# Scan stream of a conv-attention hybrid: D times x moved from diagonal matmuls to VectorE, and the steps reordered

### What is the reference?

```
xbc = silu(conv(xbc)); xh, Bm, Cm = split(xbc)           # 4 taps, 256 + 64 + 64 channels
dt  = softplus(dt + dt_bias); A = -exp(A_log)
y   = _ssd(xh, dt, A, Bm, Cm) + xh * D[None, None, :, None]   # 4 heads of 64, D: one number per head
yg  = y.reshape(b, l, D_INNER) * silu(z)
yn  = yg * rsqrt(mean(yg * yg, -1, keepdims=True) + EPS) * norm_w
return yn @ out_proj
```

### What does the change do?

The diagonal matrix and its products are gone, so that the matmuls of the term inside the chunk start and stop their PSUM region by themselves. VectorE adds D times x from the token-major copy `xn`, one head at a time, into `y0`, between the state term and the sum. TensorE, ScalarE and VectorE also go through the work of a step in another order: TensorE takes the products of item n-2 first and out_proj of item n-3 after the turn of item n; ScalarE takes the conv's base first, and the copy of the turned y after the decay; VectorE takes taps 0 and 1 before the state term and tap 2 right after it. The buffer `xn` is freed by one more semaphore.

```diff
--- before.py
+++ after.py
@@ -885,7 +885,6 @@
-        diag = sb("diag", [P, 2, 2, P])
...
             for n in range(ITEMS + 3):
+                i = n - 2
+                if 0 <= i < ITEMS:
+                    side, b, c, slot, cols = item(i)
+                    q = i % 2
+                    if i >= 1:
+                        pe.wait_ge(y_summed, i)
+                    pe.wait_ge(weighted, i + 1)
+                    pe.wait_ge(x_scaled, i + 1)
+                    for h in range(HEADS):
+                        nc.tensor.matmul(ps_y[:, 0, h * HEAD:(h + 1) * HEAD], weight[:, q, h, :], x_dt[:, q, h * HEAD:(h + 1) * HEAD],
+                                         start=True, stop=True)
+                    rows = HALVES[i % 2]
+                    if i >= 4:
+                        pe.wait_ge(state_done, i // 2 - 1)
+                    since_c = c_t[:, slot, cols] if i % 2 == 0 else bc_t[HIGH, slot, cols]
+                    nc.tensor.matmul(ps_y[:, 1, :], since_c, state[rows, B // 2 * side + b // 2, :], start=True, stop=True).then_inc(y_made, 1)
+                    if i >= 2:
+                        pe.wait_ge(state_done, i // 2)
+                    nc.tensor.matmul(ps_s[rows, 0:HP], xn[:, i % 3, HP:HP + D_STATE], x_until[:, q, :], start=True, stop=True).then_inc(state_made, 1)
                 i = n - 3
                 if i >= 0:
                     pe.wait_ge(y_gated, i + 1)
@@ -1046,34 +1064,6 @@
                     for j in range(2):
                         last = transpose(nc, ps_o[:, j * P:(j + 1) * P], y3[:, i % 2, j * P:(j + 1) * P], k["ident"][:])
                     last.then_inc(y_turned, 1)
-                i = n - 2
-                if 0 <= i < ITEMS:
-                    side, b, c, slot, cols = item(i)
-                    q = i % 2
-                    if i >= 1:
-                        pe.wait_ge(y_summed, i)
-                    for j in range(2):
-                        nc.tensor.matmul(ps_y[:, 0, j * P:(j + 1) * P], x_t[:, slot, j, cols], diag[:, side, j, :], start=(j == 0), stop=False, skip_group_check=True)
-                    pe.wait_ge(weighted, i + 1)
-                    pe.wait_ge(x_scaled, i + 1)
-                    for h in range(HEADS):
-                        nc.tensor.matmul(ps_y[:, 0, h * HEAD:(h + 1) * HEAD], weight[:, q, h, :], x_dt[:, q, h * HEAD:(h + 1) * HEAD],
-                                         start=False, stop=True, skip_group_check=True)
-                    rows = HALVES[i % 2]
-                    if i >= 4:
-                        pe.wait_ge(state_done, i // 2 - 1)
-                    since_c = c_t[:, slot, cols] if i % 2 == 0 else bc_t[HIGH, slot, cols]
-                    nc.tensor.matmul(ps_y[:, 1, :], since_c, state[rows, B // 2 * side + b // 2, :], start=False, stop=True, skip_group_check=True).then_inc(y_made, 1)
-                    if i >= 2:
-                        pe.wait_ge(state_done, i // 2)
-                    nc.tensor.matmul(ps_s[rows, 0:HP], xn[:, i % 3, HP:HP + D_STATE], x_until[:, q, :], start=True, stop=True).then_inc(state_made, 1)
-                i = n - 3
-                if i >= 0:
-                    side = item(i)[0]
-                    pe.wait_ge(y_copied, i + 1)
-                    for j in range(2):
-                        last = nc.tensor.matmul(ps_o[:, 2 * P:3 * P], y_t[:, j, :], w_out[:, side, j, :], start=(j == 0), stop=(j == 1))
-                    last.then_inc(out_made, 1)
                 if n < ITEMS:
                     side, b, c, slot, cols = item(n)
                     if n % ROUND < 4:
@@ -1087,6 +1077,13 @@
                         pe.wait_ge(bc_masked, n)
                     pe.wait_ge(c_moved[slot], 16 * (n // ROUND // 2 + 1))
                     nc.tensor.matmul(ps_g[:, 0:P], bc_t[LOW, slot, cols], c_t[:, slot, cols], start=True, stop=True).then_inc(bc_made, 1)
+                i = n - 3
+                if i >= 0:
+                    side = item(i)[0]
+                    pe.wait_ge(y_copied, i + 1)
+                    for j in range(2):
+                        last = nc.tensor.matmul(ps_o[:, 2 * P:3 * P], y_t[:, j, :], w_out[:, side, j, :], start=(j == 0), stop=(j == 1))
+                    last.then_inc(out_made, 1)
...
             for n in range(ITEMS + 3):
+                m = group_at(n - 1)
+                if m is not None:
+                    base(m)
                 i = n - 3
                 if i >= 0:
                     act.wait_ge(y_gated, i + 1)
@@ -1155,13 +1155,6 @@
                     if i >= 1:
                         act.wait_ge(squared, i)
                     nc.scalar.activation(square[:], y3[:, i % 2], ACT.Square, scale=D_INNER ** -0.5, accum_out=mean[:, i % 2:i % 2 + 1]).then_inc(squared, 1)
-                    act.wait_ge(y_turned, i + 1)
-                    if i >= 1:
-                        act.wait_ge(out_made, i)
-                    nc.scalar.activation(y_t[:].rearrange("p j l -> p (j l)"), ps_o[:, 0:2 * P], ACT.Copy).then_inc(y_copied, 1)
-                m = group_at(n - 1)
-                if m is not None:
-                    base(m)
                 if n < ITEMS:
                     side, b, c, slot, cols = item(n)
                     act.wait_ge(reach_loaded[n % 3], 16 * (n // 3 + 1))
...
                     nc.scalar.activation(decay[:, n % 2], reach[:, n % 3], ACT.Exp, scale=-1.0).then_inc(decayed, 1)
+                if i >= 0:
+                    act.wait_ge(y_turned, i + 1)
+                    if i >= 1:
+                        act.wait_ge(out_made, i)
+                    nc.scalar.activation(y_t[:].rearrange("p j l -> p (j l)"), ps_o[:, 0:2 * P], ACT.Copy).then_inc(y_copied, 1)
...
                         act.wait_ge(state_made, n - 2)
                         act.wait_ge(x_scaled, n - 2)
+                        act.wait_ge(y_skipped, n - 2)
                     nc.scalar.activation(xn[:, n % 3, :], ps_n[:, 0:HP + D_STATE], ACT.Copy).then_inc(x_kept, 1)
...
                 for j in range(2):
                     last = nc.vector.tensor_scalar(w_out[:, side, j, :], w_out[:, side, j, :], w["norm_w"][:, side, j:j + 1], None, ALU.mult)
-                for h in range(HEADS):
-                    rows, j = slice(HEAD * (h % 2), HEAD * (h % 2) + HEAD), h // 2
-                    last = nc.vector.tensor_scalar(diag[rows, side, j, :], k["ident"][rows, :], w["skip"][rows, HEADS * side + h:HEADS * side + h + 1], None, ALU.mult)
...
                 m = group_at(n - 1)
                 if m is not None:
                     tap(m, 0)
+                    tap(m, 1)
...
                     nc.vector.tensor_tensor(heads4(y0[:]), heads4(ps_y[:, 1, :]), per_head(since, i).to_broadcast([P, HEADS, HEAD]), ALU.mult).then_inc(y_since, 1)
                 if m is not None:
-                    tap(m, 1)
+                    tap(m, 2)
                 if 0 <= i < ITEMS:
                     dve.wait_ge(y_since, i + 1)
+                    dve.wait_ge(x_kept, i + 1)
+                    for h in range(HEADS):
+                        part = slice(h * HEAD, (h + 1) * HEAD)
+                        last = nc.vector.scalar_tensor_tensor(out=y0[:, part], in0=xn[:, i % 3, part], scalar=w["skip"][:, HEADS * side + h:HEADS * side + h + 1],
+                                                              in1=y0[:, part], op0=ALU.mult, op1=ALU.add)
+                    last.then_inc(y_skipped, 1)
+                    dve.wait_ge(y_skipped, i + 1)
                     if i >= 2:
                         dve.wait_ge(y_gated, i - 1)
                     nc.vector.tensor_tensor(y1[:, q], ps_y[:, 0, :], y0[:], ALU.add).then_inc(y_summed, 1)
...
                     nc.vector.tensor_tensor(state[:, B // 2 * side + b // 2, :], faded[:, i // 2 % 2], ps_s[:, 0:HP], ALU.add).then_inc(state_done, 1)
-                if m is not None:
-                    tap(m, 2)
                 i = n - 3
                 if i >= 0:
                     side, b, c, slot, cols = item(i)
```

More of the change, by code:

```diff
@@ L924, in scans @@
         y_made, state_made, state_faded, state_done = sem("y_made"), sem("state_made"), sem("state_faded"), sem("state_done")
-        y_since, y_summed, y_gated = sem("y_since"), sem("y_summed"), sem("y_gated")
+        y_since, y_skipped, y_summed, y_gated = sem("y_since"), sem("y_skipped"), sem("y_summed"), sem("y_gated")
         squared, averaged, rooted = sem("squared"), sem("averaged"), sem("rooted")
```

### Where does the old version spend its time?

How to read it: one execution, slowest core, us unless ns; L and a number is a source line. 1 busy time by engine, 2 the same in 40 slices (tenths; PEclk the granted TensorE clock), 3 DMA queues, 4 the chain that set the end, 5 groups by cost and what they waited for, 6 DMA issues and landing times. The chain is left out here.

```text
span 4138.5 us, 77816 instructions
## 1 busy us (share of the span) xinstructions
PE 3736.4 (90%) x22130; PEld 2785.0 (67%) x22130; DVE 3482.7 (84%) x5762; ACT 3300.5 (80%) x11298; POOL 2954.1 (71%) x2054
## 2 busy tenths in 40 slices
PE   5999999999999999999999999996776999999977
PEld 3777777677777777777777777774554777777645
DVE  2999999999999999999999999995775666666441
ACT  4999999999999999999999999994233777777531
POOL 1777887888878878878888788785651777777710
PEclk7999999999999999999999999998885999999968
DMA  3000000000000000000000000001101111111217
GB/s 123 22 15 14 21 14 21 14 14 21 14 21 14 14 21 14 21 14 14 21 14 21 14 16 20 14 14 31 34 28 33 53 52 53 52 53 53 95 54 258
DMA packets 97515, 146.90 MB, mean 35 GB/s; under 512 B 12632, under 2 KB 49052, under 8 KB 97244
## 3 DMA queue, kind: packets, MB, share of 16 engines
q1 hardware_dynamic: 93916, 139.78, 11.0%
q10 hardware_dynamic: 3328, 4.46, 0.3%
HBM read 114.05 MB, written 8.91 MB: 30 GB/s over the span
## 5 line engine op out<-in xcount | busy, mean ns | idle before, releaser
L428 POOL TENSOR_TENSOR a_s<-a_s,a_col_inv 128x1024 f32<-128x1024 f32 x512 | 1212.4, 2368 | 542.9 <-DVE a_col_inv L478 542.8
L377 ACT ACTIVATE a_s<-a_ps_s,a_minus_top 128x64 f32<-128x64 f32 x4096 | 1169.8, 414 | 134.2 <-DVE a_minus_top L459 117.7
L311 PEld LDWEIGHTS a_ps_z<-a_v,a_a_t 128*128 128x128 f32 x8192 | 996.4, 193 | 414.6 <-issue 210.3
L311 PE MATMUL a_ps_z<-a_v,a_a_t 128*128 128x128 f32 x8192 | 1020.5, 278 | 134.9 <-DVE acc L499 131.4
L423 POOL TENSOR_TENSOR a_s<-a_s,a_row_inv 128x1024 f32<-128x1024 f32 x512 | 1021.4, 1995 | 76.4 <-DVE a_row_inv L490 76.4
L472 DVE TENSOR_REDUCE a_col_sum<-a_s 128x64 f32<-128x1024 f32 x512 | 999.6, 1952 | 2.7 <-ACT a_s L388 2.3
L325 PE MATMUL a_ps_s<-a_k_t,a_q_t 128*128 128x512 f32 x2048 | 970.5, 596 | 0.7 <-ACT a_v L359 0.7
L377 ACT ACTIVATION_READ_ACCUMULATOR a_s<-a_ps_s,a_minus_top 128x1 f32 x3072 | 817.3, 314 | 0.0
L459 DVE TENSOR_REDUCE a_minus_top<-a_ps_s 128x8 f32<-128x512 f32 x1024 | 686.4, 670 | 31.8 <-PE a_ps_s L325 31.6
L366 ACT ACTIVATE a_a_t<-a_ps_t 128x512 f32<-128x512 f32 x1024 | 608.8, 701 | 22.4 <-PE a_ps_t L37 21.7
L325 PEld LDWEIGHTS a_ps_s<-a_k_t,a_q_t 128*128 128x128 f32 x2048 | 373.5, 193 | 373.3 <-issue 364.5
(11 more groups left out here) (227 smaller groups left out, 5076.7 us busy)
## 6 DMA issues: line engine op xcount, KB each, us to landing
a_xs<-x_t SPq DMA_DIRECT2D x65, 512.0 KB, 3.8
m_reach<-sums SPq DMA_DIRECT2D x128, 256.0 KB, 3.1
ring_w<-in_L_ffn_weight SPq DMA_DIRECT2D x128, 256.0 KB, 7.9
a_ws<-w_att SPq DMA_DIRECT2D x65, 193.0 KB, 3.9
s_x_in<-in_x SPq DMA_DIRECT2D x16, 256.0 KB, 3.2
x_t<-s_x_t ACTq DMA_DIRECT2D x16, 256.0 KB, 3.2
f_x<-in_x SPq DMA_DIRECT2D x16, 256.0 KB, 2.8
u_t_all<-f_u_t SPq DMA_DIRECT2D x16, 256.0 KB, 2.3
```

Of the source, the lines that this page charges most:

```text
L311: last = nc.tensor.matmul(ps_z[:, u % 4, :], a_t[:, u % 2, i, :], v[:, u // 8, i, :], start=(i == 0), stop=(i == TILES - 1))
L377: last = nc.scalar.activation(s[:, u % QB, g * L:(g + 1) * L], ps_s[:, u % 2, g * L:(g + 1) * L], ACT.Exp, bias=minus_top[:, u % 2, g:g + ...
L428: pool.tensor_tensor(view, view, col_inv[:, u % 2, None, :].to_broadcast([P, F, L]), ALU.mult).then_inc(scaled2, 1)
```

### How long did it take before?

| what | before |
|---|---|
| median of 3 runs | 4143.41 us (4135.47 to 4150.46) |
| profiled execution, its own time | 4140.19 us |
| its span | 4138.5 us |
| PE / DVE / ACT / POOL busy over the span | 90% / 84% / 80% / 71% |
| mean granted TensorE clock | 0.950 |
| first and last y sum (L1325) | 3196.3 and 3907.3 us |
| L1325 (y sum), one | 414 ns median |

### What was predicted before the run?

TensorE was taken to bound the scan stream; products removed and the new order, less VectorE's longer chain, were to leave about 0.4 us an item, 51 us over 128 items: 4143 less 51 is 4092 us, range 4062 to 4130.

### What happened to the run time?

Slower: a run takes 2.1% more time than it did.

| what | before | after |
|---|---|---|
| median | 4141.92 us (4135.47 to 4150.46) | 4227.85 us (4222.32 to 4238.37) |
| ratio after to before, 95% interval | | 1.0209 [1.0182, 1.0237] |
| profiled execution, its own time | 4140.19 us | 4227.72 us |
| its span | 4138.5 us | 4226.0 us |
| first to last y sum | 3196.3 to 3907.3 us (711.0) | 3191.4 to 3987.9 us (796.5) |

The kernel became slower by 86 us, 2.1%. The scan stream holds all of it: 128 items take 796.5 us in place of 711.0, or 6.2 us an item in place of 5.6.

What follows compares the result with a forecast made beforehand.

Steps and rivals of the forecast that it cites:

- TensorE bounds the stream: Scan stream, 711 us for 128 items: TensorE sets the time, busy for 140.04 of 150 us mid-stream and 93.92 of 97 at the end.
- What leaves TensorE counts nearly in full, at most 58 us: Diagonal products leave TensorE; the next matmuls start 0.45 us after them, so 128 items give back 58 us at most.
- The new order of the steps shortens the loop from one item's products to the next: Products wait only for y's sum, not behind transposes of gated y; conv base comes earlier, cutting VectorE's 138.0 us wait.
- The four operations on VectorE cost 0.7 to 1.1 us an item: Four 128x64 operations per item, estimated at about 0.28 us each, less where they overlap, lengthen the loop between products.
- What comes to VectorE finds room: VectorE, busy for 99.33 of 150 us in the scan stream, rises to near 125, still under TensorE.
- the order pays for the longer chain: The new order's shorter loop covers VectorE's longer chain in the scan stream, leaving about 0.4 us of gain an item.
- a way to a slower kernel: Four operations whole on the loop, late y copy delaying out_proj and conv: 0.2 us more an item, 4169 us; slower 0.08.

### Why was the prediction wrong?

The change made the kernel slower, 4227.85 us against 4141.92, where 4092 was forecast. The main cause is the four operations that add D times x on VectorE: with them alone left out of the changed kernel (whose output then lacks D times x) it took 4073.13 us, so they cost 155 us. They have both inputs in SBUF and stand between an item's products and the next item's; they are held up while GpSimd works, TensorE waits for them, and TensorE's clock falls behind those waits. With one change at a time, the runs give this sum:

| step | us | change |
|---|---|---|
| before | 4141.92 | |
| the new order alone, diagonal products kept | 4091.83 | -50 (-48 against the runs of before beside it) |
| the diagonal products taken out, nothing in their place | 4073.13 | -19 |
| the four operations put in, one input from PSUM (the decay of the state term left out of the output) | 4130.40 | +57 |
| both inputs from SBUF (the change) | 4227.85 | +97 |

Two more kernels held TensorE's clock at 1.00 by two extra products an item of the size of the diagonal ones. They part the waits on GpSimd from the clock, though the first of their steps changes more than one thing, as the extra products stand at another place than the diagonal ones and behind a wait for ScalarE's copy of x:

| step | us | change |
|---|---|---|
| the new order, diagonal products kept | 4091.83 | |
| four operations with one input from PSUM, two extra products | 4114.42 | +23, mostly length of the operations |
| both inputs from SBUF, two extra products | 4143.78 | +29, waits on GpSimd |
| the extra products taken out again (the change) | 4227.85 | +84, mostly TensorE's clock |

The sizes hang on the order in which the steps are taken: with the clock left free, the move of one input to PSUM is worth 97 us, since it also gives back part of the clock (0.84 to 0.93 in the middle of the stream, in the fastest of ten executions).

Point by point:

- **"TensorE bounds the stream": nearly right for before.** TensorE was busy for 140.04 of 150 us, and the waits in the rest were worth the gain of the order: with the new order and the products kept it was busy for 150.00 of 150 us.
- **"What leaves TensorE counts nearly in full, at most 58 us": wrong in size.** With the new order and neither diagonal products nor the four operations the kernel took 4073.13 us, 19 us less than with the products. TensorE was busy for 46 us less, but it waited 27 us more, mostly for ScalarE's copy of the turned y.
- **"The new order of the steps shortens the loop from one item's products to the next": right.** Alone it took 48 us off, about what was forecast for the whole change, and the taps' wait for their base fell from 138.0 to 76.3 us in 600 us.
- **"The four operations on VectorE cost 0.7 to 1.1 us an item": this is the term that was mis-sized.** The price of one was well estimated at 0.28 us: 273 ns median. But it came from operations that read PSUM, and the new ones read SBUF twice. Their mean is 439 ns in the middle of the stream and 463 ns over all of it, and the four of an item take 1.62 us on average, up to 2.7 us beside GpSimd. With one input from PSUM none of 512 took over 282 ns, and four took 0.85 us.
- **"What comes to VectorE finds room", and the order pays for the longer chain: this is the step that failed.** The forecast took it that the order would pay for VectorE's longer chain and leave 0.4 us an item. The order gave 48 us and the products 19, while the operations cost 155. Busy shares (99 of 150 us) said there was room, but the operations stand on the loop from one item's products to the next. Even with the clock held at 1.00 the operations, held up by GpSimd, had VectorE busy for 138.82 of 150 us and spent the whole gain of the order (4143.78 us).
- **TensorE's clock wasn't in the sum at all.** It was 1.00 in the middle of the stream before, and 0.84 after. In one stretch of the changed kernel TensorE was busy for 6.50 of 8.00 us at full clock, with a wait of 1.30 us for the sum of y at its end, and soon after ran for 6 us at 0.50; in the whole stream the clock fell 23 times, each time within 3 us of the start of such a wait. The same 3490 matmuls of the stream kept TensorE busy for 732.5 us, against 614.5 us at a clock of 1.00 in the kernel without the four operations: 118 us more, while its waits rose from 27 to 64 us. Two extra products an item, of no use for the result, brought the clock back to 1.00 and the time from 4227.85 to 4143.78 us. That added work made it faster shows that the 84 us aren't TensorE's work. How much of them is the shifted phase of the steps, these runs don't part.
- **What sets the clock isn't settled.** The kernel before waited 43 us in its stream, once for 1.27 us and often for 0.93, and its clock stayed at 1.00. The one whose four operations read one input from PSUM waited 44 us and never over 0.52, and its clock still fell to 0.50 nine times.
- **The forecast also named a way to a slower kernel**, at 4169 us: the four operations whole on the loop, plus ScalarE's copy of the turned y held back behind its decay. The first half was the cause; the second wasn't, since the order alone gained. The time was short by 59 us, as neither the waits on GpSimd nor the clock were priced.

The Trainium skill bears on both mechanisms. "SBUF — State Buffer", section "Who interferes with whom", says that a VectorE instruction with two SBUF inputs contends with a GpSimd instruction that reads SBUF, that the port pair they share is an exclusive lock, and that one SBUF input doesn't contend outside VectorE's two-port modes. The traces agree: up to 1377 ns with two, where GpSimd's weighting takes 1.27 us, and at most 284 ns with one, in two kernels. "TensorE: Matmul & The Clock Gate", section "What's actually happening", says that the default state is the low clock and that recent activity releases it. The traces agree in that the clock is 1.00 with TensorE busy for 150.00 of 150 us and 0.50 in the stretches after the waits.

### What carries over to other kernels?

Before moving work to an engine with idle time, ask two things: does it stand on the loop that the next step waits on, and do its operands lie where a neighbour's operations hold it up (two inputs in SBUF beside a busy GpSimd)? Take its price from an operation with its inputs in the same memories, not only of the same size. And in a stream that TensorE bounds, work taken off it is worth little if it then waits: look at the granted clock as well as at busy time, since 138.53 busy us of 150 held 644 matmuls at a clock of 0.84, and 142.94 us held 814 of the same at 1.00.

### What did the runs show of the hardware?

- Four 128x64 operations of VectorE with two SBUF inputs took 0.87 us when GpSimd was still (3 of 128 items), and 1.2 to 1.4 us (82) or 1.8 to 2.7 us (43) beside its 128x512 weighting (1.27 us) and what stands around it; a single one took up to 1377 ns against a median of 273. With one input in PSUM four took 0.85 us, beside the same weighting.
- TensorE's clock fell to 0.50 after a stretch in which TensorE was busy for 6.50 of 8.00 us, with one wait of 1.3 us and no longer pause. In the kernel whose four operations read one input from PSUM it fell nine times in a stream with no wait over 0.52 us. In the kernel with neither diagonal products nor the four operations, busy for 142.94 of 150 us, it stayed at 1.00.
- Two matmuls an item whose result nobody reads, put in together with a wait for ScalarE's copy of x, took 84 us off (2.0%).
